# Alignment walk by sums and minima, its maps moved on two queues, in a kernel of alignment, attention and experts

**Profiler page.** How to read it: one execution, slowest core, us unless ns; L and a number is a source line. 1 busy time by engine, 2 the same in 40 slices (tenths; PEclk the granted TensorE clock), 3 DMA queues, 4 the chain that set the end, 5 groups by cost and what they waited for, 6 DMA issues and landing times. The chain is left out here.

```text
span 961.3 us, 15966 instructions
## 1 busy us (share of the span) xinstructions
PE 644.6 (67%) x5046; PEld 579.7 (60%) x5046; DVE 538.4 (56%) x1777; ACT 341.5 (36%) x1113; POOL 334.3 (35%) x389
## 2 busy tenths in 40 slices
PE   0720000013588888878886289799999799999994
PEld 0510000011376666666665279799999799999994
DVE  4318885877466786677676325444455344444542
ACT  1310000000257867765775123233333233333331
POOL 4000000001870336044031237847648732234431
PEclk9965555557569999999999689999999899999997
DMA  8153111002640001001010174986595961121321
GB/s 222 46 82 61 24 34 19 2 12 71 191 133 1 12 13 56 2 29 39 2 51 29 55 224 105 291 232 209 125 264 170 284 160 22 33 33 24 66 38 16
DMA packets 83722, 83.67 MB, mean 87 GB/s; under 512 B 42856, under 2 KB 71760, under 8 KB 83536
## 3 DMA queue, kind: packets, MB, share of 16 engines
q0 software_dynamic: 26880, 60.11, 22.4%
q1 hardware_dynamic: 52288, 21.29, 9.9%
q10 hardware_dynamic: 4496, 1.57, 0.7%
HBM read 64.51 MB, written 18.38 MB: 86 GB/s over the span
## 5 line engine op out<-in xcount | busy, mean ns | idle before, releaser
L1046 PE MATMUL bank<-KZ,wsplit 128*128 128x256 f32 x1920 | 255.7, 287 | 14.1 <-POOL wsplit L573 12.6
L1046 PEld LDWEIGHTS bank<-KZ,wsplit 128*128 128x128 f32 x1920 | 243.3, 194 | 15.9 <-issue 15.9
L1421 DVE SCALAR_TENSOR_TENSOR bank<-bank,b2T,X 128x256 f32<-128x256 f32 x160 | 78.8, 493 | 189.4 <-ACT X L818 189.4
L818 ACT ACTIVATE X<-bank,b1T 128x256 f32<-128x256 f32 x160 | 75.8, 474 | 253.4 <-PE bank L1046 252.4
L1061 PE MATMUL bank<-wsplit,QT 128*128 128x256 f32 x960 | 140.7, 286 | 8.1 <-DVE QT L1406 5.8
L1061 PEld LDWEIGHTS bank<-wsplit,QT 128*128 128x128 f32 x960 | 123.4, 188 | 16.6 <-DVE QT L1406 10.1
L859 PE MATMUL bank<-CE,rowin 8*120 8x15 f32 x2 | 0.6, 366 | 147.0 <-DVE align L1157 147.0
L985 PE MATMUL bank<-ident,attention 128*128 128x128 f32 x384 | 69.6, 293 | 38.7 <-ACT attention L781 19.9
L553 POOL DMA_DIRECT2D raw<-in_W x24 | 19.7, 821 | 217.4 <-DVE r L1205 210.5
L859 PEld LDWEIGHTS bank<-CE,rowin 8*120 8x120 f32 x2 | 0.5, 292 | 147.4 <-DVE align L1157 147.4
L974 PE MATMUL bank<-KZ,QT 128*128 128x128 f32 (+1 forms) x256 | 82.5, 347 | 4.7 <-ACT KZ L740 4.7
(11 more groups left out here) (228 smaller groups left out, 1168.6 us busy)
## 6 DMA issues: line engine op xcount, KB each, us to landing
raw<-in_W POOLq DMA_DIRECT2D x24, 1024.0 KB, 6.5
wsplit<-in_W POOLq DMA_DIRECT2D x24, 1024.0 KB, 9.1
X<-expert_rows SPq DMA_DIRECT2D x21, 256.0 KB, 2.7
expert_rows<-padrow SPq DMA_DIRECT2D x8, 260.0 KB, 2.5
X<-in_x SPq DMA_DIRECT2D x8, 256.0 KB, 5.1
dist_skewed<-align SPq DMA_DIRECT2D x4, 512.0 KB
align<-dist_skewed SPq DMA_DIRECT2D x4, 512.0 KB, 6.6
out<-X SPq DMA_DIRECT2D x8, 256.0 KB, 2.1
```

The source lines that it names most:

```text
L818: act.activation(silu[:, f % 2, :], HB[f % 3][:, 0, :], ACT.Silu, bias=b1T[:, e, f:f + 1]).then_inc(s_silu, 1)
L1046: last = pe.matmul(HB[f % 3][:, j, :], w[:, c, o], x[:, c, :], start=(c == 0 and k == 0), stop=(c == 1 and k == 2))
L1421: dve.scalar_tensor_tensor(HB[f % 3][:, 0, :], HB[f % 3][:, 1, :], b2T[:, e, f:f + 1], silu[:, f % 2, :], ALU.add, ALU.mult).then_inc(s_hb, 1)
```

**Old kernel.**

| what | value |
|---|---|
| median of three runs | 960.72 us |
| the profiled execution: time, span | 963.07 us, 961.3 us |
| VectorE busy | 538.4 us (56%) |
| TensorE busy | 644.6 us (67%) |
| ScalarE, GpSimd busy | 341.5 us, 334.3 us |
| busy in 151.3 to 159.4 us | no engine |
| busy in 159.4 to 184.0 us | VectorE, 23.57 us |
| busy in 184.0 to 194.6 us | VectorE, 4.45 us |
| busy in 194.6 to 212.0 us | VectorE 14.80 us, TensorE 1.37 us |

**Task.**

```python
def _align_one(small, large):                       # 120 x 256, 256 x 256
    D = _pairwise_euclidean(small, large)
    # R[i,j] = D[i,j] + min(R[i-1,j], R[i,j-1], R[i-1,j-1])
    R = _dtw_cost(D)
    # from (119, 255) back to (0, 0): argmin of [diagonal, up, left]
    i_idx, j_idx, valid = _backtrack(R, T_small, T_large)
    contrib = small[i_idx] * valid[:, None]
    return zeros.at[j_idx].add(contrib)

x = x + vmap(_align_one)(ctx_1024, layernorm(x))
y = layernorm(x)
h = y + attention(rms_norm(y))                      # 16 heads, 4 groups, RoPE, causal
h = h + moe(rms_norm(h))                            # top 2 of 8 experts, 256 -> 1024 -> 256
return x + h
```

**Patch.** Three things are done, all in the alignment. Stores of the cost table come in batches of 8 slots instead of 16, and a segment is loaded as soon as its rows are stored, so one load is issued after the last batch. The flags become additive costs: a large constant stands where a move is not allowed, so a round of the map is a sum, a minimum, and a scan by sum and minimum, where it was two products, a sum, and a scan by product and sum; the map starts from the identity and takes 8 rounds. The other flag work comes after the last round. The 14 moves of maps are issued on two queues. In the last part the entry column of the row above is worked out from the exit column just gathered by a one-column operation, where it had a gather of its own.

```diff
-SB = 16
+SB = 8
...
-                ready = NSEG if k == NSB - 1 else max(0, (SB * k - NC) // SEG)
-                if k and loaded < ready:
-                    for j in range(k if ready < NSEG else NSB):
-                        sp.wait_ge(s_rst[j], 16 * B)
-                    for i in range(loaded, ready):
-                        src = rcost[:, PADR - 1 + SEG * i:PADR + SEG * (i + 1), :]
-                        sp.dma_start(RC[B * i:B * (i + 1), :, 1:S + 1], src).then_inc(s_rld, 16)
-                    loaded = ready
+                for last in ((k, k + 1) if k == NSB - 1 else (k,)):
+                    ready = min(NSEG, max(0, (SB * last - (NC - 1)) // SEG if last < NSB else NSEG))
+                    if loaded < ready:
+                        for j in range(last):
+                            sp.wait_ge(s_rst[j], 16 * B)
+                        for i in range(loaded, ready):
+                            src = rcost[:, PADR - 1 + SEG * i:PADR + SEG * (i + 1), :]
+                            sp.dma_start(RC[B * i:B * (i + 1), :, 1:S + 1], src).then_inc(s_rld, 16)
+                        loaded = ready
             sp.wait_ge(s_comp, 1)
-            for i in range(1, NSEG):
+            for i in range(1, NSEG, 2):
                 sp.dma_start(GC[:, i, :], GG[B * i:B * (i + 1), (SEG - 1) % 2, 2:S + 2]).then_inc(s_gc, 16)
...
+            act.wait_ge(s_comp, 1)
+            for i in range(2, NSEG, 2):
+                act.dma_start(GC[:, i, :], GG[B * i:B * (i + 1), (SEG - 1) % 2, 2:S + 2]).then_inc(s_gc, 16)
...
+            dve.wait_ge(s_pool, 4)
+            dve.memset(GG[:, :, 0:2], 0.0)
+            dve.tensor_copy(GG[:, 1, 2:S + 2], iotak[0:PS, :])
+            link(dve.tensor_scalar(iotao[:, :], iotao[:, :], -0.5, None, ALU.add))
             dve.wait_ge(s_rld, 16 * NSEG)
...
-            link(dve.tensor_tensor(A0[:, :, :], cd, MN3[:, :, :], ALU.is_le))
-            link(dve.tensor_tensor(A2[:, :, :], A2[:, :, :], A0[:, :, :], ALU.is_gt))
-            link(dve.tensor_scalar(N2[:, :, :], A2[:, :, :], 0.0, None, ALU.is_equal))
-            dve.tensor_tensor(FV[:, :, :], io2, N2[:, :, :], ALU.mult)
-            link(dve.tensor_tensor(UP[:, :, :], N2[:, :, :], A0[:, :, :], ALU.subtract))
-            dve.memset(GG[:, :, 0:2], 0.0)
-            link(dve.tensor_tensor(FV[:, :, :], FV[:, :, :], A0[:, :, :], ALU.subtract))
-            link(dve.tensor_tensor_scan(HV[:, 0, :], A2[:, 0, :], FV[:, 0, :], 0.0, ALU.mult, ALU.max))
-            link(dve.tensor_scalar(GG[:, 0, 2:S + 2], HV[:, 0, :], 0.5, OFF - 0.75, ALU.mult, ALU.add))
-            for r in range(1, SEG):
+            link(dve.tensor_tensor(N0[:, :, :], cd, MN3[:, :, :], ALU.is_gt))
+            dve.tensor_scalar(NB[:, :, :], N0[:, :, :], FAR, None, ALU.mult)
+            link(dve.tensor_tensor(A2[:, :, :], A2[:, :, :], N0[:, :, :], ALU.mult))
+            link(dve.tensor_scalar(BA[:, :, :], A2[:, :, :], -FAR, FAR, ALU.mult, ALU.add))
+            for r in range(SEG):
                 g = GG[:, (r - 1) % 2, :]
-                dve.tensor_tensor(g1[:, :], UP[:, r, :], g[:, 2:S + 2], ALU.mult)
-                link(dve.tensor_tensor(g2[:, :], A0[:, r, :], g[:, 1:S + 1], ALU.mult))
-                link(dve.tensor_tensor(g3[:, :], g1[:, :], g2[:, :], ALU.add))
-                ins = dve.tensor_tensor_scan(GG[:, r % 2, 2:S + 2], A2[:, r, :], g3[:, :], 0.0, ALU.mult, ALU.add)
+                link(dve.tensor_tensor(g1[:, :], NB[:, r, :], g[:, 1:S + 1], ALU.add))
+                link(dve.tensor_tensor(g2[:, :], g1[:, :], g[:, 2:S + 2], ALU.min))
+                ins = dve.tensor_tensor_scan(GG[:, r % 2, 2:S + 2], BA[:, r, :], g2[:, :], 0.0, ALU.add, ALU.min)
                 if r < SEG - 1:
                     link(ins)
             ins.then_inc(s_comp, 1)
-            rest = lambda t: t[:, 1:SEG, :].rearrange("p r j -> p (r j)")
-            link(dve.tensor_tensor_scan(rest(HV), rest(A2), rest(FV), 0.0, ALU.mult, ALU.max))
-            link(dve.tensor_scalar(rest(FP), rest(HV), 0.5, OFF - 0.75, ALU.mult, ALU.add))
+            link(dve.tensor_scalar(N2[:, :, :], A2[:, :, :], 0.0, None, ALU.is_equal))
+            link(dve.tensor_tensor(FV[:, :, :], io2, N2[:, :, :], ALU.mult))
+            link(dve.tensor_tensor(FV[:, :, :], FV[:, :, :], N0[:, :, :], ALU.add))
+            rows = lambda t: t[:, :, :].rearrange("p r j -> p (r j)")
+            link(dve.tensor_tensor_scan(rows(HV), rows(A2), rows(FV), 0.0, ALU.mult, ALU.max))
...
+            link(dve.tensor_scalar(EF[:, SEG - 1:SEG], EF[:, SEG - 1:SEG], WHOLE - OFF, None, ALU.add))
             for r in range(SEG - 1, -1, -1):
+                link(dve.scalar_tensor_tensor(junk[0:PS, :], iotaw[0:PS, :], EF[:, r:r + 1], HV[:, r, :],
+                                              ALU.is_equal, ALU.mult, accum_out=HF[:, r:r + 1]))
                 if r:
-                    link(dve.scalar_tensor_tensor(junk[0:PS, :], iotak[0:PS, :], EF[:, r:r + 1], FP[:, r, :],
-                                                  ALU.is_equal, ALU.mult, accum_out=EF[:, r - 1:r]))
-                link(dve.scalar_tensor_tensor(junk[0:PS, :], iotak[0:PS, :], EF[:, r:r + 1], HV[:, r, :],
-                                              ALU.is_equal, ALU.mult, accum_out=HF[:, r:r + 1]))
+                    link(dve.tensor_scalar(EF[:, r - 1:r], HF[:, r:r + 1], 0.5, WHOLE - 1.0, ALU.mult, ALU.add))
```

More of the change, by code:

```diff
@@ L26 @@
 OFF = 1024.0
+FAR = 8192.0
+WHOLE = 1.5 * 2 ** 23
 RW = D + META
@@ L84, in xattn_moe_kernel @@
         MN3 = carve(PS, SEG, S)
-        A0 = carve(PS, SEG, S, dt=fp16)
         A2 = carve(PS, SEG, S, dt=fp16)
         N2 = carve(PS, SEG, S, dt=fp16)
-        UP = carve(PS, SEG, S, dt=fp16)
+        N0 = carve(PS, SEG, S, dt=fp16)
+        BA = carve(PS, SEG, S, dt=fp16)
+        NB = carve(PS, SEG, S, dt=fp16)
         FV = carve(PS, SEG, S, dt=fp16)
         HV = carve(PS, SEG, S, dt=fp16)
-        FP = carve(PS, SEG, S, dt=fp16)
         GG = carve(PS, 2, S + 2, dt=fp16)
@@ L94, in xattn_moe_kernel @@
         g2 = carve(PS, S, dt=fp16)
-        g3 = carve(PS, S, dt=fp16)
         GC = carve(B, NSEG, S, dt=fp16)
@@ L100, in xattn_moe_kernel @@
         iotak = carve(P, S, dt=fp16)
+        iotaw = carve(P, S)
         iotao = carve(P, S, dt=fp16)
@@ L480, in _ @@
             pool.memset(RC[:, :, 0:1], BIG).then_inc(s_pool, 1)
+            pool.iota(iotaw[:, :], pattern=[[1, S]], base=int(WHOLE), channel_multiplier=0,
+                      allow_small_or_imprecise_dtypes=True)
             pool.iota(iotak[:, :], pattern=[[1, S]], base=int(OFF), channel_multiplier=0,
@@ L1124, in _ @@
                                        ALU.min, ALU.add).then_inc(s_slot, 1)
+            dve.wait_ge(s_pool, 4)
+            dve.memset(GG[:, :, 0:2], 0.0)
+            dve.tensor_copy(GG[:, 1, 2:S + 2], iotak[0:PS, :])
+            link(dve.tensor_scalar(iotao[:, :], iotao[:, :], -0.5, None, ALU.add))
             dve.wait_ge(s_rld, 16 * NSEG)
-            dve.wait_ge(s_pool, 4)
             cd, cu, cl = RC[:, 0:SEG, 0:S], RC[:, 0:SEG, 1:S + 1], RC[:, 1:SEG + 1, 0:S]
@@ L1175, in _ @@
             dve.wait_ge(s_exp2, 1)
-            dve.tensor_scalar(EI[:, :], pC[1][0:T1, 0, 0:B], -OFF, None, ALU.add)
-            link(dve.tensor_copy(HI[:, :], pC[1][0:T1, 1, 0:B]))
+            dve.tensor_scalar(EI[:, :], pC[1][0:T1, 0, 0:B], -WHOLE, None, ALU.add)
+            link(dve.tensor_scalar(HI[:, :], pC[1][0:T1, 1, 0:B], -0.5, None, ALU.add))
             def add_x(b):
```

**Effect.** The edit saved 1.2% of the run time.

The changed kernel takes 948.62 us (median of six runs, 944.55 to 952.93), the one before 960.73 us (median of six, 957.42 to 965.27). The ratio is 0.9879, 95% interval 0.9853 to 0.9904: 12.1 us less, 1.2%. The profiled execution has a span of 947.2 us, 14.1 less than the one of before.

A forecast was written before the change was run, and what follows sets the result against it. VectorE's serial walk was taken to bound the kernel, each microsecond moving the end one for one; gains of 3.0 + 4.0 + 2.9 + 2.5 = 12.4 us take 960.7 to 948.3; predicted 948 us, range 943 to 953.

The forecast's parts named there:

- The tail of the cost table: From the cost recurrence's last slot to the walk's start: one load after the last stores, not four; gain about 3 us.
- Flags and maps: From the walk's start to the last round's end on VectorE: 20.5 us against 24.5, gain 4.0 us.
- The moved maps: Behind the last scan: with two queues VectorE's own work, about 7.8 us, sets the end instead of transfers; gain 2.9 us.
- The rows: Row picks: fifteen gathers become eight plus eight one-column additions at 0.15 us each; 5.4 us against 7.9, gain 2.5.
- The strongest way to the other side: After the walk: TensorE's clock returns no earlier, or 20 us later; up to 12 us given back, end about 961.

**Why the prediction came out right, and where its terms were off.**

**The main cause.** The kernel is 12.1 us faster (ratio 0.9879, interval 0.9853 to 0.9904) because VectorE's serial path through the alignment walk is 12.5 us shorter in the profiles, and everything behind the walk waits for it. That it waits was shown with a large dose: 26.7 us of repeated scans put into the walk made the kernel 27.6 us longer, by the medians (24 to 32 by an estimate from the intervals against the kernel before). One for one fits this, and a loss of a fifth does not. From the start of attention to the end the profiles have 725.7 us before, 726.2 after and 725.7 with the repeated scans.

**The sum.** The prediction gave four parts of the walk 12.4 us together and put the end at 948.3; the parts measured 12.5 and the kernel took 948.62. Each part came out for the reason given, but two of the four were off by 0.3 us, one up and one down, and that these cancelled is luck.

**The totals of the single parts** say less than the stretches. With the flag passes put back ahead of the rounds, with one queue for the maps, with four loads behind the last stores, and with the products put back into the rounds, the kernel took 950.7 to 951.2 us, 2.1 to 2.5 more than changed, where the stretches had 2.3 to 3.4. With a second gather per row put back it took 946.87, 1.8 less, where the stretches had 2.9 more; its profile was 6.3 us shorter from the start of attention to the end, with TensorE's clock at 1.00 in 40 to 50 us of attention, where the changed kernel had 0.52. So what one part alone is worth at the end is argued from its stretch and the large dose, and not shown by its own total.

**The tail of the cost table** was put at 3.0 us and measured 3.3 (9.15 to 5.84 us from the last slot to the walk). The reason given, one load behind the last stores instead of four, is the one that showed: with the small batches kept, but the last four segments loaded together, the gap was 9.23 us again. The load that waits took 2.8 us instead of the 5.6 of four, as forecast; the other 0.5 is that it goes out 3.0 us behind the last slot instead of 3.5, where the prediction had left some 0.2 for the smaller batch.

**Flags and maps** were put at 4.0 us and measured 4.07 (24.44 to 20.37 us from the walk's start to the last round's end). Seven rounds of 1.58 us became eight of 1.37 at the same cost, and the flags ahead of them fell from 13.5 to 9.45 us. With the two products, the sum and the product scan of before put back, but in the new order, the stretch took 22.63 us, so the order (start from the identity, leave what only the row columns need for later) gives 1.8 us and the arithmetic 2.3: shorter rounds pay for the eighth round, and cheap one-input scalings replace passes with two inputs (0.69 against 1.23 us).

**The moved maps** were put at 2.9 us and measured 2.96 (10.76 to 7.80 us from the last round to the first of the 14 gathers that chain the maps). The forecast that VectorE's own 7.8 us would end last held, by a small margin: with its three flag passes put back ahead of the rounds, the gathers started 6.99 us after the last round, released by the transfers. With one queue in the changed kernel the stretch was 11.12 us. I had put issuing seven transfers on each queue at 4.7 us; it took 5.4 on one and 5.05 on the other, 0.78 and 0.72 us each, where one queue alone paid 0.70 each. This hid under VectorE's work.

**The rows** (fifteen gathers made eight, with eight one-column additions) were put at 2.5 us and measured 2.21 (8.16 to 5.95 us from the pick of the segment's column to the spread of the row columns). The term missed is the one-column operation: estimated at 0.15 us, it takes 0.15 busy and 0.19 from start to start, eight times over. With two gathers per row put back the part was 8.15 us again.

**The strongest way to the other side** was that TensorE's clock would not return earlier with the work. It did: 40 to 50 us into attention it stands at 0.50 before and 0.52 after, and at 1.00 in the 50 us behind that in both, though attention starts at 220.97 us instead of 235.64.

**What the sum did not hold.** The profiled execution gained 14.1 us. Of this, 2.0 us were an earlier first slot (68.30 against 70.33), ahead of all that was changed. In the profiles of the seven kernels of this case with the change or a part of it, the first slot began between 67.2 and 69.6 us, a spread of 2.4 us in code that is the same up to there. So scatter is the likely cause; only one profile of the kernel before, at 70.3, stands against them.

**What to carry to other kernels.**

When small transfers follow a serial chain, look at the work behind their issue: work that their issue does not need belongs there, and it is free until it is as long as issue and landing together (here 7.8 us of work against 7.0, so the last 0.8 us was paid). When a path is serial on one engine and later stages wait for it, count its operations from start to start: a round with one fewer gave 0.21 us, a gather replaced by a one-column addition 0.34. Judge parts worth 2 to 4 us in a kernel of 950 by their stretches in the profile, and show once with a large dose that the stretch reaches the end.

**What the runs showed of the hardware that was not expected.**

- Executions of one program scatter by 8 us in 950 (the changed kernel 944.55 to 952.93), and the granted clock scatters with them: 0.857 in the slowest of its runs, 0.867 in the fastest. In one profile TensorE's clock stood at 1.00 from 40 to 50 us into attention, where the seven others have means of 0.50 to 0.83, and the time from the start of attention to the counts of routed rows was 306.0 us there against 310.5 in the changed kernel. That kernel, the one with two gathers per row put back, had 2.9 us more work on its path and still the lower median, 946.87 us.
- The f16 pass with two inputs over 2,048 columns takes 1.23 us where the f32 one takes 2.29, and the one-input scaling 0.69. The Trainium skill's page "VectorE: DVE Perf Modes", section "The perf-mode tier table (the rule you actually need)", has the same ladder for bf16: a pass with two inputs reaches the double rate, a pass with one input four times. The scan is slower than all of them: with f16 throughout it takes 4.42 us for 2,048 columns and 0.69 for 256, so (4.42 - 0.69) / 1,792 = 2.1 ns a column, and 0.69 with products as with sums and minima. An f32 scan of that size is in none of the kernels, so whether f16 gains anything in a scan is not shown.
- Four loads of 72 KB took 5.6 to 6.2 us from the first one's issue to the walk's start, and the one that waits in the changed kernel 2.8 (its issue of 0.26 us ends at 150.10 + 1.44 = 151.54, so it begins at 151.28; the walk starts at 154.10).
